# Turning rows by transfers in two stages of a two-layer decoder kernel

## The edit

Both kinds of turn leave TensorE. In the feed-forward stage VectorE and ScalarE split the normalised rows in SBUF (`part_hi`, `part_lo`), and the sync queue turns both parts with one transposing transfer. In the projection loop `z` and the normalised rows are split and turned in the same way; banks, `z_parts`, `zT` and `row_parts` are doubled, and the loops are unrolled. The logits of the first 13 tiles are taken inside the loop, those of the last 3 after two chunks of the shared expert. The first two experts are loaded in 16 pieces during the loop. The transfer `tail` is issued ahead of the first row turns, and the expert stage waits for experts 2 and 3 only when a slot needs them.

```diff
+            def turn_parts(g, tile, i):
+                sp.wait_ge(p_lo, tile + 1)
+                t = GT * g + i % GT
+                sp.dma_start_transpose(xT[:, :, t * P:(t + 1) * P],
+                                       parts_of(0 if tile < GT else 1, i)).then_inc(p_turned[i % 2], 16)
...
+            for n in range((EXPERTS + 1) * KC):
...
+                sp.dma_start(unit_f32[:, n % 2, :], weights).then_inc(u_loaded[n % 2], 16)
+                if n:
+                    store_unit(n - 1)
+                    g, c = 1 + (n - 1) // FC, (n - 1) % FC
+                    if g < GROUPS - 1 and B_PARTS <= c < B_PARTS + GT:
+                        turn_parts(g + 1, 2 * GT * g - GT + c - B_PARTS, c - B_PARTS)
+                    at = c - (C_PARTS if g < GROUPS - 1 else B_PARTS)
+                    if 0 <= at < GT:
+                        turn_parts(g - 1, 2 * GT * g - (0 if g < GROUPS - 1 else GT) + at, at)
...
+            def turn_z(t):
+                sp.wait_ge(g_lo, done(g_lo, t))
+                if t >= 2:
+                    sp.wait_ge(g_wo, done(g_wo, t - 2))
+                sp.dma_start_transpose(zT[:, t % 2], z_parts[:, t % 2].rearrange("p s d -> p (s d)")).then_inc(z_turned[t % 2], 16)
+            def turn_normalised(t):
+                sp.wait_ge(row_lo, done(row_lo, t))
+                parts = row_parts[:, t % 2].rearrange("p s d -> p (s d)")
+                sp.dma_start_transpose(xT[:, :, t * P:(t + 1) * P], parts).then_inc(row_turned[t % 2], 16)
+                sp.dma_start(row_store[t * P:(t + 1) * P, :], parts).then_inc(row_stored[t % 2], 16)
...
+            for s in range(-1, TILES + 2):
+                if inside(s + 1):
+                    turn_z(s + 1)
+                if inside(s - 2):
+                    turn_normalised(s - 2)
+                if s >= 1 and parts_left:
+                    load_part(*parts_left.pop(0))
...
             sp.wait_ge(d_scattered, 16 * TOP_K * TILES)
+            sp.dma_start(tail[:], sorted_x.rearrange("(i p) w -> p i w", p=P)[:, :, DIM:ROW]).then_inc(tail_loaded, 16)
             for i in range(XR):
                 turn_rows(i)
             for e in (2, 3):
                 sp.dma_start(*expert_weights(e)).then_inc(e23_loaded, 16)
-            sp.dma_start(tail[:], sorted_x.rearrange("(i p) w -> p i w", p=P)[:, :, DIM:ROW]).then_inc(tail_loaded, 16)
...
-            def transpose_half(g, half, s, n, slot):
...
-                    for k in range(KC):
-                        last = pe.transpose(bank[at][:, k * P:(k + 1) * P], xn[:, i, k * P:(k + 1) * P], ident[:])
...
-            def transpose_z(t):
...
-            def transpose_rows(t):
...
+            for s in range(TILES + 1):
+                if inside(s + 1):
+                    gate_project(s + 1)
+                if inside(s - 1):
+                    out_project(s - 1)
+                if inside(s - 4) and s - 4 < TILES - LATE_ROWS:
+                    router_logits(s - 4)
...
-            shared_up(0)
-
+            up_chunk(0)
+            up_chunk(1)
+            for t in range(TILES - LATE_ROWS, TILES):
+                last = router_logits(t)
+            last.then_inc(d_logits, 1)
+            up_chunk(2)
+            up_chunk(3)
             pe.wait_ge(d_chosen, 1)
...
-            def half_hi(g, half, n, slot):
...
+            def part_hi(xn_ready, normalised, turned, i, parts):
+                act.wait_ge(xn_ready, normalised)
+                if turned is not None:
+                    act.wait_ge(p_turned[i % 2], turned)
+                act.activation(parts[:, 0:DIM], xn[:, i, :], ACT.Copy).then_inc(p_hi, 1)
...
-            def half_lo(g, half, n, slot):
...
+            def part_lo(tile, i, parts):
+                dve.wait_ge(p_hi, tile + 1)
+                dve.tensor_tensor(parts[:, DIM:2 * DIM], xn[:, i, :], parts[:, 0:DIM], ALU.subtract).then_inc(p_lo, 1)
...
-            def rows_lo(t):
...
+            place(dve.scalar_tensor_tensor(late[:], tile_expert[:], 1.5, late[:], ALU.is_gt, ALU.add))
```

More of the change, by code:

```diff
@@ L94, in build_decoder_pair @@
         bank = [top.enter_context(nc.psum_tensor(f"bank{i}", [P, 512], F32)) for i in range(8)]
+        with ExitStack() as over_expo:
+            sb(over_expo, "raw_and_expo", [P, 5120], F32)
+            xn_parts = sb(over_expo, "xn_parts", [P, 2, 2 * DIM], F16)
         ffn_w = ExitStack()
@@ L269, in build_decoder_pair @@
         d_y_ps, d_acc = sem("d_y_ps", 2 * GT), sem("d_acc", GT)
-        row_hi, row_lo, row_stored = sem("row_hi"), sem("row_lo", 1), sem("row_stored", 16)
+        row_hi, row_lo = sem("row_hi"), sem("row_lo")
+        row_stored, row_turned = ([sem(f"row_{n}{i}") for i in range(2)] for n in ("stored", "turned"))
         t_thi, t_tlo = sem("t_thi"), sem("t_tlo", 1)
@@ L295, in build_decoder_pair, with parts_before, turns_by, parts_of @@
         b_scaled = sem("b_scaled", GT)
[L300 to L314, removed]
+        B_STATS, B_PARTS, C_STATS, C_PARTS = 1, 3, 6, 8
+        def parts_before(g, b_rows):
+            if isinstance(g, int):
+                return 0 if g == 0 else 2 * GT * g - GT
+            return g * (2 * GT) - (GT if b_rows else 0)
+        def turns_by(g, b_rows, i):
+            if isinstance(g, int) and g == 0 and i < 2:
+                return None
+            return (parts_before(g, b_rows) + (i - i % 2)) * 8
+        def parts_of(g, i):
+            if isinstance(g, int) and g == 0:
+                return unit_split[:, i % 2].rearrange("p s u -> p (s u)")[:, 0:2 * DIM]
+            return xn_parts[:, i % 2]
         waits_passed = sem("waits_passed")
@@ L375, in _ @@
                 load_raw(i)
+            for i in range(GT):
+                turn_parts(1, i, i)
             sp.wait_ge(w_quant, done(w_quant, FC - 1))
@@ L381, in _ @@
             pairs_of = experts_in[0:EXPERTS].rearrange("(a b) p k u -> b k a p u", b=2)
[L382 to L388, removed]
-            for k in range(KC):
[L390 to L394, removed]
+            for n in range((EXPERTS + 1) * KC):
+                e2, u = divmod(n, 2 * KC)
+                sp.wait_ge(u_lo, room(u_lo, n))
+                shared_unit = e2 == EXPERTS // 2
+                weights = experts_in[EXPERTS, :, u, :] if shared_unit else pairs_of[u // KC, u % KC, e2]
+                sp.dma_start(unit_f32[:, n % 2, :], weights).then_inc(u_loaded[n % 2], 16)
[7 more added lines that the diff above has]
+                        turn_parts(g - 1, 2 * GT * g - (0 if g < GROUPS - 1 else GT) + at, at)
+            store_unit((EXPERTS + 1) * KC - 1)
             sp.wait_ge(b_resid, TILES)
@@ L510, in row_deviation, with tile_steps @@
                 pool.tensor_tensor(row_rstd[:, bass.ds(t, 1)], row_vareps[:, bass.ds(t, 1)], minus_half[:, 0:1], ALU.pow).then_inc(nd["rstd"], 1)
[L512 to L528, removed]
+            def tile_steps(s):
+                if inside(s - 2):
+                    row_deviation(s - 2)
+                if inside(s + 2):
+                    group_deviation(s + 2)
+                    gamma_beta(s + 2)
+            for s in range(-2, TILES + 2):
+                tile_steps(s)
             pool.wait_ge(g_resid, done(g_resid, TILES - 1))
@@ L585, in _ @@
             pe.wait_ge(ident_ready, 1)
[L587 to L591, removed]
             def transpose_inputs(b):
@@ L688, in down_chunk, with ffn_group @@
                 last.then_inc(b_down, 1)
[L690 to L701, removed]
+            def ffn_group(g, c_rows=True):
+                for c in range(FC):
+                    gate_up(g, c, g * FC + c, c % 2)
+                    if c:
+                        down_chunk(g, c - 1)
+                    elif c_rows:
+                        down_chunk(g - 1, FC - 1)
             pe.wait_ge(nb["lo"], done(nb["lo"], 0))
@@ L705, in _ @@
             with pe.Fori(1, GROUPS - 1) as g:
+                for i in range(2):
+                    hold(pe, p_turned[i], g * (16 * GT // 2))
                 ffn_group(g)
-            ffn_group(GROUPS - 1, b_rows=False)
+            for i in range(2):
+                pe.wait_ge(p_turned[i], 16 * (GT // 2 + (GROUPS - 2) * GT - GT // 2))
+            ffn_group(GROUPS - 1)
             down_chunk(GROUPS - 1, FC - 1)
@@ L761, in _ @@
             pe.wait_ge(filled, 2)
+            for i in range(2):
+                pe.wait_ge(p_turned[i], 16 * GT * (GROUPS - 1))
             queries_scores(0)
@@ L773, in gate_project @@
                 for k in range(KC):
-                    tok = bass.ds(t * P, P)
+                    tok = slice(t * P, (t + 1) * P)
                     for n, (part, w) in enumerate(((xT_hi, wgo_hi), (xT_hi, wgo_lo), (xT_lo, wgo_hi))):
-                        last = pe.matmul(bank[0][:], part[:, k, tok], w[:, 0, k, :],
+                        last = pe.matmul(bank[t % 2][:], part[:, k, tok], w[:, 0, k, :],
                                          start=(k == 0 and n == 0), stop=(k == KC - 1 and n == 2))
@@ L778, in gate_project @@
```

(158 more changed lines are left out.)

249 lines of the change are left out of this document (78 added, 171 removed).

## The program it belongs to

```python
x = x + L0_xattn(layernorm(x), ctx, mask)
x = x + L0_ffn(layernorm(x), gate, up, down, scales)         # 512 -> 1536 -> 512, float8-rounded weights
x = x + L1_xattn(layernorm(x), ctx, ctx, Wh, wg, wo, ...)    # 4 heads; relu(x @ wg) * groupnorm(O) @ wo
x = x + L1_ffn(layernorm(x), router, w1, w2, sw1, sw2, sw3)  # top 2 of 8 experts of width 352, and a shared expert

def L1_xattn(...):
    ...
    Y = (O - mu) / sqrt(var + GN_EPS) * gamma + beta
    return relu(x @ wg) * Y @ wo
def L1_ffn(...):
    logits = x @ gate_w.T                     # (2048, 8), softmax, top 2, normalised
    for e in experts: moe += cw[:, e] * (silu(x @ w1e[:, :352]) * (x @ w1e[:, 352:])) @ w2e
    shared = (silu(x @ sw1.T) * (x @ sw2.T)) @ sw3.T
    return moe + shared
```

## The kernel as it stood

| what | before |
|---|---|
| median of 3 runs | 990.27 us |
| profiled execution: time / span | 988.73 us / 986.9 us |
| TensorE, VectorE, ScalarE, GpSimd busy | 862.6, 491.3, 287.1, 274.7 us |
| 147 to 427 us (feed-forward): TensorE busy, VectorE busy, granted clock | 253.3 and 188.0 of 280 us, 0.97 |
| 515 to 615 us (projection loop): TensorE busy, VectorE busy, granted clock | 94.6 and 81.3 of 100 us, 0.97 |
| 615 to 635 us: TensorE busy, granted clock | 10.7 of 20 us, 0.68 |
| 635 to 745 us (shared expert): TensorE busy, granted clock | 99.0 of 110 us, 0.93 |
| 745 to 764 us: TensorE busy, granted clock | 11.3 of 19 us, 0.77 |
| 764 to 987 us (experts): TensorE busy, DMA share | 207.5 of 223 us, 0.86 |
| TensorE's wait at the first expert product, for GpSimd's signal that experts 2 and 3 are loaded | 11.0 us |
| issue of one turn of sorted rows on the sync queue, median and longest; to landing, median | 1.31 and 4.49 us; 4.4 us |

### Its profile

The page is one execution under the profiler, slowest core; times in us unless marked ns, Lnnn a source line. Parts: engine busy times, 40 slices in busy tenths (PEclk is TensorE's granted clock), DMA queues, the critical chain, the costliest instruction groups (busy, mean ns, idle before and its releaser), DMA issues. The chain is left out here.

```text
span 986.9 us, 14312 instructions
## 1 busy us (share of the span) xinstructions
PE 862.6 (87%) x4423; PEld 462.9 (47%) x4423; DVE 491.3 (50%) x886; ACT 287.1 (29%) x470; POOL 274.7 (28%) x245
## 2 busy tenths in 40 slices
PE   3887877999998989869979999699965999999993
PEld 3554533444444434445544554454423555555551
DVE  4489597577586566742227888562231121212120
ACT  1221212234434444532212333211101232323231
POOL 1111143210000000000015554126510456555555
PEclk9899998999999999979999999699987999999997
DMA  9811021335655555493015111514798898989984
GB/s 308 320 64 64 0 97 64 141 115 181 218 171 196 188 195 186 140 347 131 0 66 216 43 43 43 189 57 182 218 385 279 125 130 132 134 131 129 134 125 60
DMA packets 129553, 146.78 MB, mean 149 GB/s; under 512 B 81888, under 2 KB 95968, under 8 KB 129504
## 3 DMA queue, kind: packets, MB, share of 16 engines
q1 hardware_dynamic: 112448, 114.36, 39.7%
q0 software_dynamic: 14944, 22.85, 12.1%
q10 hardware_dynamic: 2112, 8.91, 2.2%
HBM read 70.85 MB, written 57.35 MB: 130 GB/s over the span
## 5 line engine op out<-in xcount | busy, mean ns | idle before, releaser
L574 POOL DMA_INDIRECT out<-xn,tail x78 | 121.1, 1553 | 126.1 <-ACT xn L1133 78.3
L664 PE MATMUL bank<-xT_hi,wq 128*128 (+1 forms) x384 | 147.4, 384 | 6.0 <-DVE xT_lo L1308 3.4
L899 PE MATMUL bank<-experts,xgT 128*128 x468 | 142.6, 318 | 11.0 <-POOLq L564 11.0
L664 PE MATMUL bank<-xT_lo,wq 128*128 (+1 forms) x384 | 147.1, 383 | 0.0
L900 PE MATMUL bank<-experts,xgT 128*128 x468 | 142.5, 317 | 0.0
L1625 DVE SCALAR_TENSOR_TENSOR th<-bank,tg 128x352 f32<-128x352 f32 x39 | 20.5, 525 | 160.1 <-ACT tg L1122 159.8
L917 PE MATMUL bank<-experts,thT 128*128 x351 | 84.1, 386 | 10.4 <-DMA thT<-th_parts 9.2
L462 POOL TENSOR_SCALAR vareps<-meanvar 128x2 f32<-128x2 f32 (+1 forms) x16 | 7.2, 447 | 308.8 <-DVE meanvar L1240 238.0
L685 PE MATMUL bank<-wq,fT_hi 128*128 128x512 f16 x192 | 75.1, 391 | 18.9 <-DVE fT_lo L1321 13.8
L685 PE MATMUL bank<-wq,fT_lo 128*128 128x512 f16 x192 | 75.2, 392 | 0.0
L899 PEld LDWEIGHTS bank<-experts,xgT 128*128 128x128 f16 x468 | 46.4, 99 | 39.1 <-issue 11.8
(11 more groups left out here) (216 smaller groups left out, 1486.1 us busy)
## 6 DMA issues: line engine op xcount, KB each, us to landing
unit_f<-in_experts SPq DMA_DIRECT2D x36, 544.0 KB, 4.4
split_w<-unit_split SPq DMA_DIRECT2D x36, 544.0 KB, 3.0
sorted_x<-pad_row SPq DMA_DIRECT2D x3, 3341.0 KB, 25.4
raw<-in_ffn SPq DMA_DIRECT2D x12, 768.0 KB, 4.4
experts<-split_w SPq DMA_DIRECT2D x4, 2176.0 KB, 16.6
experts<-split_w ACTq DMA_DIRECT2D x4, 2176.0 KB, 22.8
x_res<-in_x SPq DMA_DIRECT2D x8, 512.0 KB, 9.9
ctxT<-in_ctxT SPq DMA_DIRECT2D x8, 512.0 KB, 9.7
```

The lines of the kernel that those rows point to most:

```text
L574: pool.indirect_dma_start(o, bass.IndirectOffsetOnAxis(tail[:, i, 0:1], 0), ty[:, i % YR, half[h]], None, compute_op=ALU.add,).then_inc(t_ ...
L664: last = pe.matmul(bank[at][:], wq[:, c, (t * KC + k) * P:(t * KC + k + 1) * P], part[:, k, bass.ds(g * GW, GW)], start=(k == 0 and part i ...
L899: pe.matmul(bank[2 * half][:, 0:HID], rows, experts[:, home, at:at + HID], start=first, stop=end)
```

## On the chip

New time over old: 0.9616, so faster.

The changed kernel takes 952.02 us (951.23 to 954.08, 4 runs), the kernel before 990.72 us with its run beside it: ratio 0.9616, 95% interval 0.9578 to 0.9654, 38.7 us less by the medians. The spans of the two profiled executions differ by 34.6 us: the one of the changed kernel is the slowest of its four. The forecast of 935 us (908 to 960) holds the time; its sum of 55 us was 16 us too large.

What follows compares the result with a forecast made beforehand. The prediction took the kernel to be bound by TensorE nearly throughout. Its terms, 20 + 10 + 17 + 12 - 4 = 55 us, gave 935 us, 8 times in 10 between 908 and 960.

Steps and rivals of the forecast that it cites:

- sum of 55 us: Whole kernel: predicted total gain, 20 + 10 + 17 + 12 - 4 us, giving 935 us.
- About 20 of the stage's 280 us should go: Feed-forward stage: 96 transposes leaving TensorE cost 26 us at most, less where they overlap; about 20 us gained.
- 16 x 0.6 = 10 us: Projection loop: each of 16 tiles falls from 6.32 to about 5.7 us, VectorE becoming the limit; 10 us gained.
- About 17 us: Last product (614 us) to shared expert (635 us): two chunks (12 us) fill TensorE's wait, most logits enter the loop.
- About 12 of these 19 us: Expert start: tail first, first experts in pieces, later wait for experts 2 and 3 remove about 12 us of waits.
- - 4 us: Expert stage: weight loads moved into it may cost 4 us there, subtracted from the gains.

## Looking back

### Why the prediction held although half of its steps did not

**What the time came from.** The main cause of the 38.7 us is the feed-forward stage, about half of it in two equal parts. The turns of the normalised rows left TensorE: with these alone back on TensorE the kernel took 961.35 us in place of 952.02, 9.3 us. And the sync queue's loop over the expert weight units was written out: the kernel before with only this took 981.97 in place of 991.15 us, 9.2 us. A further 4.3 us are the start of the expert stage (tail first, experts 2 and 3 awaited only when needed): with it put back the kernel took 956.31 us. The rest, some 16 us, was not isolated; the two traces place most of it between the end of the feed-forward stage and the first scatter, where the distance between the kernels grows from 16.9 to 30.4 us: 3.2 us in the projection loop, 4.8 us between its last output product and the last logits, 4.6 us in the routing.

**"About 20 of the stage's 280 us should go" with the turns.** The mechanism was right, the size twice too large: 9.3 us. The forecast took 273 ns for each of 96 transposes on TensorE. That is the length of one instruction, and they overlap: in the kernel before eight of them last 1.04 us, and the next product starts 0.88 us after the first of the eight, 0.11 us for each (TensorE, 233 to 234 us):

```profile
233.39 1.04 PE L674 MATMUL bank<-ident,xn 128*128 128x128 f32 x8
...
234.27 0.38 PE L664 MATMUL bank<-xT_hi,wq 128*128 x1
```

The group's row said as much: 80 of them kept TensorE busy for 10.4 us, 0.13 us each; the forecast read its mean and not its busy time. At 0.11 us the 96 are 10.6 us. In the second and third of the four groups of tiles, where 32 transposes go from each, a group takes 63.5 us in place of 68.8 us with the turns put back: 3.5 of these 5.3 us are the transposes, and 1.5 us a wait of TensorE for the split of the turned rows that went with them. The last group gains 1.6 us for 16 transposes. The first takes 2.1 us longer: there TensorE waits for VectorE's low parts of the products (15.6 us, 10.5 with the turns put back), so work taken from TensorE comes out as waiting.

The Trainium skill (VectorE: DVE Perf Modes, The three transpose paths) gives TensorE 390 ns and a transposing transfer 1,309 ns for a 128x128 block of bf16. The trace has a turn of eight such blocks landing after 3.2 us (median) on its own queue; slower to arrive than eight transposes at 0.11 us, as the page has the order of the two, but well under eight times the page's figure (10.5 us, an estimate from it). It is cheaper here all the same, because TensorE does not pay.

**What the prediction did not name: the unit loop.** The diff shows it, and I read it as a rewriting. It is worth as much as the turns: 9.2 us. In the rolled loop the eighth store of a pass stood ahead of the next pass's first load, ScalarE waited for units up to 5.7 us, and work that TensorE needs stood behind that wait. The forecast feared that the turns would make the sync queue late with unit loads. ScalarE now waits for units in 19 places, 21.0 us in all (5 places and 16.9 us before), but for 2.6 us at most, and TensorE's waits from 120 us to the end of the stage are 19.3 us, against 21.6 with the turns put back on it and 25.1 before.

**"16 x 0.6 = 10 us" in the projection loop.** 3.2 us from the first to the last output product. The steady pace is near what was forecast, 5.8 us a tile in place of 6.3, where VectorE and GpSimd hand a tile to each other (the normalised tile, `y_gamma`, `y`, the product `z`): from 520 to 590 us VectorE is busy 61.8 and GpSimd 50.2 of 70 us. That this hand-over sets the pace, and not VectorE's work alone as forecast, is not shown by a run. At the end of the loop there is no gate product left to hide a transfer: the last two output products wait 2.8 and 2.7 us for turned `z`.

**"About 17 us" from filling TensorE's gap before the shared expert and moving most logits into the loop.** The filling, 12 us of it, failed. TensorE did start the shared expert 37 us earlier, but with the two chunks moved back behind the logits the kernel took 952.99 us, the same within the spread. The filled gap was paid out as a wait of 6.7 us for VectorE, which itself waits for the scatter, and whatever was left of it does not show in the time. What did come is the part for the logits: 192 router products took 5.3 us on the chain of the kernel before, 36 are left in the changed one, and the stretch from the last output product to the last logits is 4.8 us shorter. The forecast also read the row at 614.1 us as the last product of the loop; it is the turn of the last `z`, and the last output product starts at 618.4 us. I summed TensorE's idle time where the chain of waits was what had to be summed.

The routing behind it became 4.6 us shorter, which the forecast did not have. In the kernel before, VectorE has hidden products of the shared expert in the middle of its routing and waits there for TensorE; in the changed kernel these chunks are finished when VectorE comes to them, and the wait is gone. With the two chunks behind the logits the routing took the same 20.2 us, so this comes from where the hidden products stand, and not from the filled gap; no run isolates it. VectorE's waits in the kernel before, 635 to 660 us:

```profile
DVE hp L1549 <- PE bank L854: 5.8, 2, 4.3
```

**"About 12 of these 19 us" at the start of the expert stage.** 9 us at the first down product, but 4.3 us in the time, measured with the tail and the wait for experts 2 and 3 put back (the loads of the first two experts in pieces stayed). The waits of 11 us for experts 2 and 3 and of 7.7 us behind the tail are gone; a new one of 10.8 us took their place, for the turn of the first hidden rows. The turn alone is not slow (3.2 us in the projection loop): 13 MB of weights for experts 2 to 7 are issued between 686 and 704 us and the DMA engines are full at 418 GB/s. With the loads of experts 6 and 7 spread over later slots the wait was 5.1 us and the kernel took 947.04 us. With VectorE taking two more hidden products before its wait for the scatter instead, the shared expert ended 8.7 us earlier and released the weights of experts 4 and 5 earlier; the tail landed after 36.5 us in place of 9.1, the row turns stood behind it, and the kernel took 957.2 us. The Trainium skill (DMA: Bandwidth & Descriptors, Rules for kernel authors) says that transfers issued by different engines run on the same 16 DMA engines and interleave. By that rule, which these two runs bear out, it does not help the turns that ScalarE issues the weights.

**"- 4 us" in the expert stage.** The size came out, 4.8 us: from the first to the last down product 214.7 us in place of 209.9. But all of it lies between the first and the second, 12.7 us in place of 7.9; from the second to the last both kernels take 200.2 us. It is the same jam: TensorE waits 2.2 us for a row turn that lands behind the last weights, and then 20 expert products run at the low clock where 4 did. So weight loads do not slow the stage as such; they slow its first slot.

So the terms were 20, 10, 17, 12 and -4. The runs and traces show 9, 3, 5, 9 and -5 (the last two together 4 in the time), beside 9 us from a loop that was not in the sum and 5 us from the shorter routing. That the time lies in the range is in part luck: with only the terms that the forecast had, at their measured sizes (9.3, 3.2, 4.8 and 4.3 us), the kernel would take about 969 us by this estimate, above the range, and what the sum did not hold brought it back.

### What to carry to other kernels

Before a gap of the busiest engine is counted as a gain, follow the chain of waits past it: where a chain beside that engine sets the next stage, filled gaps come out as waits further on. Price a pipelined instruction by the pace of a row of them, not by its own length. Keep bulk loads that are needed late away from the moment when small transfers and turns are on the chain, and when a loop that issues prefetches is rolled up, look at what its last step must wait for before the next pass may load.

### What the hardware showed

- A transposing transfer of 128 x 1,024 float16 takes 1.3 us to issue on the sync queue and lands 3.2 us (median) after that starts, in the projection loop. While 13 MB of plain loads were in flight it took up to 10 us to issue and 20.4 us to land. Directly behind the tail one took 7.7 us to issue, and 35.6 us where ScalarE's queue had loads in flight that held the tail up. The issuing queue stands meanwhile, and whatever comes behind it waits too.
- The tail, about 5,000 pieces of 8 bytes, lands in 9.1 us with no weights in flight and in 42.8 us behind 4.4 MB of weights with 8.7 MB on the other queue. Where weights were in flight it landed with the last of them or about 1 us later: at 759.8 us (weights 758.8) in the kernel before, at 712.9 (712.9) with VectorE's two products moved forward, at 729.4 (728.4) with the tail behind the loads again.
- TensorE's granted clock is 0.60 in the mean of the stretch with its 10.8 us wait and 0.50 and 0.51 in the two behind it, 1.2 of 2.4 GHz; from 736.8 us on it is 1.00. At the low level the first nine down products take 4.0 us (1.9 later), and the expert products up to 736.8 us follow each other every 0.29 us (0.15 later). So the low clock behind the wait cost about 5 us on top of it. The kernel before pays much of that too: 20 of its first expert products follow each other every 0.29 us behind its 11.0 us wait, and its first nine down products also take 4.0 us. The stretches of the changed kernel (us; busy us and count of TensorE, PEld, VectorE, ScalarE, GpSimd; granted clock, DMA share, GB/s):

```profile
725.00:730.70 5.70, 3.55 (x9) 0.99 (x7) 0.56 (x1) 0.70 (x2) 0.00 (x0) 0.50 1.11 354
730.80:736.80 6.00, 6.00 (x22) 3.20 (x23) 0.00 (x0) 0.00 (x0) 3.29 (x2) 0.51 0.90 153
736.80:743.00 6.20, 6.20 (x39) 3.63 (x38) 1.08 (x2) 1.72 (x4) 2.36 (x2) 1.00 0.26 44
```
